# Three stages of one block: an FFN head woven among its units, and a convolution in PSUM between turns

## The edit

In FFN2 the first half's head joins the weave under a plan of its own (AHEAD_OF_UNITS): its places at 0 come before the first unit, and its ScalarE roots, and TensorE's transpose of the shares, come at places 4 and 5. The gates of the first four units are a ReLU on ScalarE in place of VectorE. The second half's head gets the plan BEHIND_HEAD, with its norm and most of its copies at place 4. The router's weights are transposed first, the logits wait for one quarter each, and the rounded parts of x are made from the copy in SBUF. In both FFN stages one sigmoid and one copy on ScalarE become two copies on VectorE, and a one-column square root is put at its own place ahead of the roots, so that the function table is loaded there. FFN1's second head gets other places.

In the state-space stage the first blocks are begun between the transposes of the quarters; the running sum of a block stays in PSUM until its last tap; dt has matmuls of its own, all done by the sixth block, and its softplus on ScalarE stands among the blocks; z follows four blocks behind, and the SiLU of the blocks is spread among them. The first two R tiles are made before the wait for the exponentials.

```diff
     side = iter(side)
     due = next(side, None)
+    while due is not None and due <= 0:
+        due = next(side, None)
     for k, _ in enumerate(main):
         while due is not None and due <= k + 1:
             due = next(side, None)
...
+AMONG_UNITS = HeadPlan(var=3, rows=(5, 6, 7, 8, 9, 10, 11, 12), turn=(13, 17), taken=(14, 15, 16, 18, 19, 20), router=21,
+                       logits=(23, 24, 25, 26), score=27, route=28, every=1.25, table=36, root=55, square=57, newton=58, store=63, kept=64)
+BEHIND_HEAD = HeadPlan(var=1, rows=(4,) * HT, turn=(8, 8), taken=(4, 4, 4, 4, 6, 7), router=8,
+                       logits=(8, 8, 12, 13), score=14, route=17, every=1.7, table=30, root=53, square=55, newton=56, store=62, kept=63)
+AHEAD_OF_UNITS = HeadPlan(var=0, rows=(0,) * HT, turn=(0, 0), taken=(0,) * 6, router=0, logits=(0, 0, 0, 0), score=0, route=0,
+                          every=0, table=0, root=4, square=4, newton=0, store=5, kept=0)
...
+        if self.first:
+            yield at.turn[0]
+            pe.wait_ge(router.rw_in, 16)
+            nc.tensor.transpose(self.rw_bank[:, 0:E_ALL], router.rw[:], m.ident[0:E_ALL, 0:E_ALL]).then_inc(router.turned, 1)
...
             yield at.logits[k]
-            if k == 0 and self.before is None:
+            if self.before is None:
                 pe.wait_ge(router.ready, 1)
+            pe.wait_ge(self.xnT_ready, half)
+            if not self.spare and not self.first:
+                pe.wait_ge(self.x_low, half)
...
-            nc.scalar.activation(score, self.logit_bank, ACT.Sigmoid)
             nc.scalar.activation(self.c_bank, self.logit_bank, ACT.Sigmoid).then_inc(self.score_ready, 1)
-            yield at.route
-            a.wait_ge(self.sums_ready, 1)
-            nc.scalar.copy(t.sfc.rearrange("p t e -> p (t e)"), self.logit_bank).then_inc(self.sums_ready, 1)
+        if not self.spare:
+            yield at.table
+            a.wait_ge(self.score_ready, 1)
+            nc.scalar.activation(t.warm[:], self.m.ones[:, 0:1], ACT.Sqrt).then_inc(self.warmed, 1)
...
+        if self.first:
+            v.wait_ge(router.turned, 1)
+            nc.vector.tensor_copy(router.rwT[:], self.rw_bank[:, 0:E_ALL]).then_inc(router.ready, 1)
         if self.spare:
             self.norm.vector_guess(v)
         yield at.rows[0]
@@ -488,19 +507,26 @@
             self.norm.vector_rows(v, self.b * HT + k, 1)
         for j in range(QH):
             cols = slice(j * BANK, (j + 1) * BANK)
-            yield at.turn[j] + at.split[0] - 1
+            yield at.taken[3 * j]
             v.wait_ge(self.turned, j + 1)
             if self.before:
                 v.wait_ge(self.before.x_low, QH)
             nc.vector.tensor_copy(t.xnT[:, cols], self.turn_bank[j]).then_inc(self.xnT_ready, 1)
-            if not self.spare:
-                yield at.turn[j] + at.split[0]
+            if not self.spare and not self.first:
+                yield at.taken[3 * j + 1]
                 nc.vector.tensor_copy(self.xh[:, cols], self.turn_bank[j]).then_inc(self.x_high, 1)
-                yield at.turn[j] + at.split[1]
+                yield at.taken[3 * j + 2]
                 v.wait_ge(self.x_high, j + 1)
                 tt(self.xl[:, cols], self.turn_bank[j], self.xh[:, cols].bitcast(F32), ALU.subtract).then_inc(self.x_low, 1)
-        yield at.router + at.split[0] - 1
-        if self.before is None:
+        if self.first:
+            for j in range(QH):
+                cols = slice(j * BANK, (j + 1) * BANK)
+                v.wait_ge(self.xnT_ready, j + 1)
+                nc.vector.tensor_copy(self.xh[:, cols], t.xnT[:, cols]).then_inc(self.x_high, 1)
+                v.wait_ge(self.x_high, j + 1)
+                tt(self.xl[:, cols], t.xnT[:, cols], self.xh[:, cols].bitcast(F32), ALU.subtract).then_inc(self.x_low, 1)
+        yield max(at.router, at.taken[-1])
...
-            tt(s_bank, score_bank, router.cbias[:].unsqueeze(1).broadcast_to([P, HT, E_ALL]),
-               ALU.add).then_inc(self.sums_ready, 1)
+            ch.add(nc.vector.tensor_copy(score, score_bank))
+            ch.link(tt(s_bank, score_bank, router.cbias[:].unsqueeze(1).broadcast_to([P, HT, E_ALL]), ALU.add))
+            yield more()
+            ch.link(nc.vector.tensor_copy(sfc, s_bank))
...
+        early_gates = SHARED * QH if heads[0] else 0
...
+                if n < early_gates:
+                    a.wait_ge(u.up_done, n + 1)
+                    if n >= GATE_SLOTS:
+                        a.wait_ge(u.square_done, n - GATE_SLOTS + 1)
+                    nc.scalar.activation(gated[:, n % GATE_SLOTS, :], hid[:, n % HID_SLOTS, :], ACT.Relu
+                                         ).then_inc(u.gate_done, 1)
...
+                if n < early_gates:
+                    yield
+                    continue
+                if early_gates and n == early_gates:
+                    v.wait_ge(u.gate_done, early_gates)
...
             def side():
+                if heads[0]:
+                    yield from head(heads[0], eng)
                 yield from head(heads[1], eng)
                 yield from tail(eng)
-            if heads[0]:
-                run(head(heads[0], eng))
             weave(units(eng), side())
...
-                for q in range(2, NQ):
-                    ln.tensor_quarter(pe, q)
                 pe.wait_ge(w_loaded, 64)
-                for n in range(NU):
-                    q, blk = n // CB, n % CB
-                    if blk == 0:
-                        pe.wait_ge(ln.ready, q + 1)
-                    if n >= 2:
-                        pe.wait_ge(conv_read, n - 1)
-                    mm(ps[:, 2 + n % 2, :], wx[:, blk, :], xnT[:, q * BANK:(q + 1) * BANK],
-                       start=True, stop=True).then_inc(conv_done, 1)
-
-                    if n >= 2:
-                        pe.wait_ge(zd_read, n - 1)
-                    mm(ps[:, 4 + n % 2, 0:ZD], xnT[:, n * P:(n + 1) * P], wzd[:],
-                       start=True, stop=True).then_inc(zd_done, 1)
+                for n in range(NU + Z_LAG):
+                    if n < NU:
+                        q, blk = n // CB, n % CB
+                        if blk == 0:
+                            pe.wait_ge(ln.ready, q + 1)
+                        if n >= 2:
+                            pe.wait_ge(conv_read, n - 1)
+                        mm(ps[:, 2 + n % 2, :], wx[:, blk, :], xnT[:, q * BANK:(q + 1) * BANK],
+                           start=True, stop=True).then_inc(conv_done, 1)
+                    if n + 2 < NQ:
+                        ln.tensor_quarter(pe, n + 2)
+                    if DT_FROM <= n < DT_FROM + NQ:
+                        pe.wait_ge(ln.ready, NQ)
+                        for t in range(QT * (n - DT_FROM), QT * (n - DT_FROM + 1)):
+                            last = mm(ps[:, 6, t * SH:(t + 1) * SH], xnT[:, t * P:(t + 1) * P], wzd[:, INNER:ZD],
+                                      start=True, stop=True)
+                        last.then_inc(dt_done, 1)
+                    if n >= Z_LAG:
+                        z = n - Z_LAG
+                        if z == 0:
+                            pe.wait_ge(ln.ready, NQ)
+                        if z >= 2:
+                            pe.wait_ge(z_read, z - 1)
+                        mm(ps[:, 4 + z % 2, 0:INNER], xnT[:, z * P:(z + 1) * P], wzd[:, 0:INNER],
+                           start=True, stop=True).then_inc(z_done, 1)
...
-                for n in range(NU):
+                def conv_in(n):
                     q, blk = n // CB, n % CB
                     s, c0 = q // 2, (q % 2) * BANK
                     a.wait_ge(conv_done, n + 1)
-
-                    act(xc[:, blk, s, c0:c0 + BANK], ps[:, 2 + n % 2, :], ACT.Identity,
+                    if n >= 2:
+                        a.wait_ge(conv_ready, n - 1)
+                    act(ps[:, n % 2, :], ps[:, 2 + n % 2, :], ACT.Identity,
                         bias=cbias[:, blk:blk + 1], scale=tap[:, CONV - 1, blk:blk + 1]).then_inc(raw_ready, 1)
                     if s:
                         a.wait_ge(conv_ready, n - 2 * CB + 1 if c0 else CB * (SEQ // BANK - 1) + blk + 1)
                     nc.scalar.copy(raw[:, blk, CONV - 1 + c0:CONV - 1 + c0 + BANK],
                                    ps[:, 2 + n % 2, :]).then_inc(conv_read, 1)
-                    a.wait_ge(zd_done, n + 1)
-                    nc.scalar.copy(dtr[:, n, :], ps[:, 4 + n % 2, INNER:ZD]).then_inc(padded, 1)
-                    act(sz[:, n, :], ps[:, 4 + n % 2, 0:INNER], ACT.Silu).then_inc(zd_read, 1)
-                a.wait_ge(v_loaded, 96)
-                act(alog[:], alog[:], ACT.Exp).then_inc(aexp_ready, 1)
-                a.wait_ge(sum_ready, 1)
-                act(softplus[:, 7, :, :], softplus[:, 0, :, :], ACT.Relu).then_inc(sides_ready, 1)
-                act(softplus[:, 8, :, :], softplus[:, 0, :, :], ACT.Relu, scale=-1.0).then_inc(sides_ready, 1)
-                a.wait_ge(abs_ready, 1)
```

(104 more changed lines are left out.)

6 lines of the change are left out of this document (3 added, 3 removed).

## The program it belongs to

```python
def relu2(x): return jnp.square(jax.nn.relu(x))
def _route(xf, router_w, correction_bias):            # 64 experts in 8 groups
    scores = jax.nn.sigmoid(xf @ router_w.T)
    sfc = scores + correction_bias[None, :]
    top2, _ = jax.lax.top_k(sfc.reshape(T, G, E // G), 2)
    _, gidx = jax.lax.top_k(top2.sum(-1), TOPK_GROUP) # 4 groups
    ...
    _, tidx = jax.lax.top_k(masked, K)                # 8 experts
    tw = jnp.take_along_axis(scores, tidx, axis=1)
    return tidx, tw / (tw.sum(-1, keepdims=True) + 1e-20) * SCALE
# FFN: sum over e of combine[:, e] * (relu2(xf @ up_w[e]) @ down_w[e]) + relu2(xf @ shared_up_w) @ shared_down_w
def _mamba3(x, ...):
    zxbcdt = x @ W_in                                 # z: 256, xBC: 512, dt: 4 columns
    ...
    xc = silu(conv_b + sum(conv_w[k] * xp[:, k:k + L] for k in range(4)))
    ...
    dt = jax.nn.softplus(dt + dt_bias)
    dA = jnp.exp(dt * -jnp.exp(A_log))
    ...                                               # scan over tokens, gate by silu(z), norm, W_out
```

## Baseline

| | |
|---|---|
| time, median of 3 runs | 1070.11 us (1068.12 to 1075.61) |
| time of the profiled execution | 1073.45 us, its span 1071.7 us |
| mean granted TensorE clock | 0.926 of full speed |
| busy share of the span | PE 89%, DVE 74%, ACT 64%, POOL 47% |
| FFN1 | ends at about 683 us of the span |
| state-space stage | about 684 to 830 us, its chunk scan from 743 us |
| FFN2 | from about 831 us to the end |
| granted clock, 850 to 860 us | 0.50, with no matmul in it |
| granted clock, 880 to 1060 us | 1.00, TensorE busy 58.76 us of 60 or more |

### One profiled run, no edit

How to read it: one execution, slowest core, us unless ns; L and a number is a source line. 1 busy time by engine, 2 the same in 40 slices (tenths; PEclk the granted TensorE clock), 3 DMA queues, 4 the chain that set the end, 5 groups by cost and what they waited for, 6 DMA issues and landing times. The chain is left out here.

```text
span 1071.7 us, 21301 instructions
## 1 busy us (share of the span) xinstructions
PE 948.9 (89%) x7613; PEld 562.8 (53%) x7613; DVE 793.7 (74%) x2112; ACT 683.1 (64%) x1065; POOL 498.7 (47%) x542
## 2 busy tenths in 40 slices
PE   3899999999999999878999999782887269999998
PEld 1423333333333333336887888532666148878886
DVE  7689999999999999757686555496876675775553
ACT  5216666666666666465888888496333138888886
POOL 4401102101210110206898999516662038988997
PEclk9659999999999999898999999896988569999999
DMA  4950224141314320006666577100000046667973
GB/s 97 254 160 10 83 71 93 37 117 49 81 44 122 58 47 2 2 12 164 180 189 176 168 190 195 30 1 0 0 0 1 3 111 173 194 170 164 216 193 97
DMA packets 80614, 105.93 MB, mean 99 GB/s; under 512 B 18252, under 2 KB 41602, under 8 KB 80514
## 3 DMA queue, kind: packets, MB, share of 16 engines
q1 hardware_dynamic: 78631, 102.43, 36.8%
q10 hardware_dynamic: 1883, 2.21, 0.7%
HBM read 95.84 MB, written 8.52 MB: 97 GB/s over the span
## 5 line engine op out<-in xcount | busy, mean ns | idle before, releaser
L801 POOL TENSOR_TENSOR f_act_low<-f_act,f_act_high 128x512 fp32r<-128x512 f32 x272 | 347.7, 1295 | 142.9 <-ACT f_act_high L777 135.2
L1710 DVE CUSTOM_DVE_ANT_0 at_rows<-at_rows,at_table_max 128x512 f32<-128x512 f32 x512 | 343.0, 716 | 41.2 <-PE at_rows L1488 31.7
L1657 ACT ACTIVATE at_prob<-at_cols 128x1024 f32<-128x1024 f32 x256 | 248.2, 1021 | 160.1 <-PE at_cols L1529 160.1
L816 DVE SCALAR_TENSOR_TENSOR f_gated<-f_hid,f_cw 128x512 f32<-128x512 f32 x256 | 175.9, 691 | 131.8 <-ACT f_act L782 90.4
L782 ACT ACTIVATE f_act<-f_gated 128x512 f32<-128x512 f32 x272 | 171.8, 632 | 86.5 <-DVE f_gated L816 68.9
L777 ACT CAST f_act_high<-f_act 128x512 fp32r<-128x512 f32 x272 | 164.7, 606 | 0.0
L1541 PE MATMUL at_pv<-at_prob,at_v_stack 128*32 128x512 f32 x1024 | 138.1, 612 | 0.4 <-ACT at_prob L1657 0.4
L1529 PE MATMUL at_cols<-at_table_cols,flip_sum 64*64 64x512 f16 x2048 | 138.4, 382 | 0.0
L1488 PE MATMUL at_rows<-at_k_stack,at_q_stack 48*64 48x512 bf16 x1024 | 117.6, 410 | 4.2 <-DVE at_maxima L1710 2.6
L748 PE MATMUL f_acc<-f_act_high,wd_high 128*128 128x512 f32 x272 | 107.8, 396 | 3.8 <-POOL f_act_low L801 3.8
L748 PE MATMUL f_acc<-f_act_high,wd_low 128*128 128x512 f32 x272 | 106.3, 391 | 0.0
(11 more groups left out here) (341 smaller groups left out, 1269.5 us busy)
## 6 DMA issues: line engine op xcount, KB each, us to landing
f_cw<-f_c_rows SPq DMA_DIRECT2D x256, 256.0 KB, 4.4
at_table_cols<-bias_rows SPq DMA_DIRECT2D x64, 124.0 KB, 4.5
at_table_max<-bias_rows SPq DMA_DIRECT2D x12, 480.0 KB, 4.5
at_q_stack<-q_parts SPq DMA_DIRECT2D x32, 96.0 KB, 2.5
at_k_stack<-k_parts SPq DMA_DIRECT2D x24, 96.0 KB, 3.3
at_raw_weights<-in_L_ffn_up_w_dram SPq DMA_DIRECT2D x8, 256.0 KB, 4.2
at_raw_weights<-in_L_ffn_down_w_dram SPq DMA_DIRECT2D x8, 256.0 KB, 5.5
at_table_max<-bias_rows ACTq DMA_DIRECT2D x4, 480.0 KB, 6.7
```

Of the source, the lines that this page charges most:

```text
L801: nc.gpsimd.tensor_tensor(act_l[:, n % PART_SLOTS, :], act[:, n % ACT_SLOTS, :], act_h[:, n % PART_SLOTS, :].bitcast(F32), ALU.subtract).t ...
L816: ins = nc.vector.scalar_tensor_tensor(out=gated[:, n % GATE_SLOTS, :], in0=hid[:, n % HID_SLOTS, :], scalar=0.0, in1=cw[:, k % C_SLOTS, u ...
L1657: act(prob[:, S % 2, 2 * hp:2 * hp + 2, :], s2[:, hp, :, :], ACT.Exp).then_inc(exp_done, 1)
L1710: nc.vector.tensor_tensor_reduce(out=slot, in0=slot, in1=t_max[:, 2 * p.hp + j, c:c + BANK][:, ::-1], scale=1.0, scalar=-3.0e38, op0=ALU.a ...
```

## On the chip

New time over old: 0.987, so faster.

The changed kernel took 1057.53 us (median of 4 runs, 1054.49 to 1058.8) beside 1069.11 us for the kernel before on the same chip: a ratio of 0.987, 95% interval 0.9837 to 0.9902. The time lies inside the predicted range, 2.5 us above its likeliest case.

What follows compares the result with a forecast made beforehand. Two serial stretches were taken as the bound: the dt chain before the scan and FFN2's head before its routed units. Minus 7 us, minus 7 us, another 1 us for the table and nothing in FFN1 gave 1055 us, from 1047 to 1065.

Steps and rivals of the forecast that it cites:

- 8 us predicted: FFN2: minus 7 us from earlier shares and an earlier first routed gate, and another 1 us from the table loaded ahead.
- the first routed gate: FFN2: the gate that came at 876.48 would come at 872 to 873, with TensorE 7 us further on.
- The first point: FFN2: first units' matmuls move beside the routing; TensorE has eight units' up matmuls done by the first routed gate.
- The second: FFN2's head: logits start some 3.5 us earlier, and shares asked for at 867.89 are asked for near 864.5.
- The third: FFN2: the second head's norm (870.88 for 4.14 us) and its transposes fall into the flight of the shares.
- "nothing" predicted: FFN1: no gain, as it is bound by TensorE at full clock and nothing is taken from it.
- 7 us predicted: State-space stage: the scan starts near 735 to 736 instead of 743, minus 7 us.
- dt's early start: Before the scan: dt made by the sixth block, its chain starting about 10 us earlier and ending near 732.
- the term for the taps: Before the scan: VectorE's 36 taps with the sum in PSUM, put at 36 us from about 696.
- three table loads woven in: Before the scan: ScalarE, with SiLU and these loads woven in, needs about as long as VectorE's taps.
- a quicker tap: State-space convolution: a VectorE tap, 0.81 us each before, put at 0.75 with the sum in PSUM.
- strongest way to the other side: ScalarE stalls VectorE every block, VectorE waits for second-head transposes, FFN1's places stall units: near 1074 us; no own chance.

## Review

### Why the prediction was right in sum and wrong in its parts

The change took the kernel from 1069.11 to 1057.53 us (0.987, interval 0.9837 to 0.9902); 1055 was predicted, in a range of 1047 to 1065. By stage lengths in the two profiles FFN2 gave 7.4 us, FFN1 4.5 and the state-space stage 2.1; putting one stage back at a time returned 5.4 to 6.7 us, 4.6 us and 2.1 to 3.1 us. The main cause is that TensorE stands still less at the start of the two FFN stages: in FFN2 it has its first units' work done while VectorE routes (147 matmuls in the first 60 us where it had 115, worth some 7.2 us), and in FFN1 it no longer stands 4.7 us behind a norm.

- **FFN2: 8 us predicted (7 and 1 for a function table loaded ahead), 7.4 measured.** The prediction said that the first units' matmuls move beside the routing, that the logits start 3.5 us and the shares are asked for 3.4 us earlier, and that the second half's norm falls into the flight of the shares. It put the first routed gate 40 to 41 us after the start of the stage (44.8 before), with eight units' up matmuls done; both came true (40.7 us, eight units). The first point is shown: with the four units put behind the head again the stage grew by 3.6 us. The second was half as large, 36.2 to 34.7 us after the start of the stage. The logits started only 2.6 us earlier, because VectorE stood 1.4 us for the router's weights ahead of its norm; two copies on VectorE cost 0.2 us more than the saved sigmoid gave; and one small operation of the routing, 0.20 us before, took 1.11 us while GpSimd worked beside it (0.20 again with the units behind the head). The third was true and worth nothing by itself: with the second head's old places put back, the stage stayed at 232.9 us, since the first routed gate then waited 3.9 us for its shares. What the table gave was not measured apart; 3.8 of the 7.4 us are shared among the quicker head, the table loads and the second head's places.
- **FFN1: "nothing" predicted, 4.5 us measured.** The step that failed is the sentence that FFN1 is bound by TensorE at full clock and nothing is taken from it. The rows on record with it show that for FFN2 alone, and for its later part. In the first 10 us of FFN1 TensorE stood still for 4.72 us behind the second half's norm, placed at unit 4; the change moves the transposes to unit 13. With the old places put back, a gap of 4.69 us and 206.4 us of FFN1 were there again. The prediction had seen the very same wait in FFN2, and did not look for it in FFN1, which runs the same code.
- **State space: 7 us predicted, 2.1 to 3.1 measured.** Right was that dt's early start takes the decays off the path (they now end 4 us ahead of the last tap, a tap being one multiply-add of a convolution block on VectorE, where they ended 4 us behind it) and that a tap takes 0.75 us. Wrong was the term for the taps, 36 us from about 696 us on the old time axis, which is 8.7 us after the start of the stage. They began 10.1 us after it, as before; asking for the convolution's weights first took 1.0 us off that. And they took 39.8 us, because VectorE stood still for 3.1 us behind ScalarE's SiLU and exponential tables. The prediction had listed "three table loads woven in" and set ScalarE's work equal to VectorE's, but not counted that two of the loads, in one piece, are longer than what two buffers between the engines let VectorE live on. With the weights asked for first, the two tables loaded in different blocks, a third bank for z, and z three blocks behind in place of four, the taps took 36.8 us and the way from the start of the stage to the scan 48.3 us, 7.4 less than before: the size that was predicted, from a kernel that was not this one.
- **What the sum in PSUM did.** The prediction took it as a quicker tap. With the sum back in SBUF the median tap was as quick (0.752 us), but VectorE and GpSimd held each other up: one tap took 4.9 us, GpSimd's dt operations doubled, and the way to the scan grew by 3.9 to 4.9 us. Without that part of the change it was 57.5 us long, where the kernel before had 55.7.

That the total came out right is luck: a miss of 4.5 us in FFN1 and one of 4 to 5 us in the state-space stage have opposite signs. The prediction's strongest way to the other side was not seen: FFN1's new places stalled nothing, ScalarE held VectorE up at two blocks (2.25 and 0.87 us) and not at each, and VectorE's wait for the second head's transposes in FFN2, 1.5 us, was over before the shares had landed.

On table loads the Trainium skill ("ScalarE: Activation LUTs", section "What ACT_TABLE_LOAD costs") gives about 1283 ns for a load and 2.66 us for a switch with a drain. Here a load took 1.28 us, and the next operation on ScalarE began some 10 ns after it (709.74 and 1.28, then 711.03): the load agrees, and no drain is seen. Its section "Table sets: the hidden batching unit" asks for calls to be batched by set. Here the number of switches was kept, and what paid, with the third bank, was to place two of them in different blocks (48.3 against 50.2 us with the loads in one piece).

### What to carry to other kernels

A wait found in one stage is to be looked for in every stage that runs the same code, in the first microseconds above all, since a share of 100% over the rest hides it. When two engines hand blocks to each other through two buffers, count each long single piece of one of them (a table load, a norm) against the time that the other can live on its buffers, not only the sums of work; and when an order is changed on one engine, look at what an in-order neighbour will then wait for. Where runs differ by more than the effect, cut the traces at marks that all kernels share and compare stage lengths: here an FFN2 left as it was repeated within 1.6 us, and FFN1 within 0.6 us but for one run, where the whole times of one kernel spread by 4 to 10 us. Count the busiest engine's operations in the first stretch as well: where it is busy without a break behind that, the count gives most of the difference in time.

### What the runs showed that was not expected

The time up to FFN1, which no edit touches on purpose, went from 472.4 to 482.5 us over the runs. The first 100 us of two of them, at 481.07 (the kernel before) and 472.37 us (with the state-space stage put back), by windows: span, busy time of PE, PEld, DVE, ACT and POOL, granted clock, DMA share, GB/s.

```profile
0.00:100.00 100.00, 77.53 (x557) 30.28 (x557) 78.19 (x234) 40.24 (x48) 28.27 (x55) 0.76 0.51 139
```

```profile
0.00:100.00 100.00, 77.22 (x625) 29.94 (x625) 82.20 (x250) 43.78 (x51) 28.74 (x56) 0.86 0.50 140
```

The granted clock was 0.76 in the slower and 0.86 in the quicker one, with 557 and 625 matmuls done. The scan, with the same 400 matmuls in each run, shows the same: 86.98 us at 0.96 in the version with three banks, 91.27 us at 0.87 in the one with the old order on ScalarE.

```profile
727.68:814.66 86.98, 67.12 (x400) 54.40 (x400) 68.07 (x180) 33.30 (x91) 47.44 (x62) 0.96 0.00 0
```

```profile
727.28:818.55 91.27, 74.66 (x400) 59.97 (x400) 65.17 (x180) 33.32 (x91) 47.43 (x62) 0.87 0.00 0
```

That the clock goes with the length is shown in these two pairs; what set it apart between these runs, whose work in these stretches is the same, stays open.
